# One-hots of three table pairs over odd rows and an odd width, low parts in pieces of 256, and two small moves

**Profile.** How to read it: one execution, slowest core, us unless ns; L and a number is a source line. 1 busy time by engine, 2 the same in 40 slices (tenths; PEclk the granted TensorE clock), 3 DMA queues, 4 the chain that set the end, 5 groups by cost and what they waited for, 6 DMA issues and landing times.

```text
span 388.8 us, 10410 instructions
## 1 busy us (share of the span) xinstructions
PE 343.2 (88%) x4277; PEld 332.8 (86%) x4277; DVE 254.7 (65%) x598; ACT 180.8 (47%) x383; POOL 277.5 (71%) x268
## 2 busy tenths in 40 slices
PE   0559627997799999999999999999999999999987
PEld 0559616996699998999899989999899989999887
DVE  5477545994379753994399565985299457944353
ACT  2434733426352464428363465337352646246453
POOL 6888877877777777777777777877777777777000
PEclk9988875999999999999999999999999999999999
DMA  7997642834234523643253423552253434452000
GB/s 183 248 240 185 217 124 55 209 83 158 82 91 125 163 56 83 141 141 96 80 124 95 160 58 97 134 167 56 83 134 97 147 83 97 118 166 52 20 3 1
DMA packets 39227, 45.21 MB, mean 116 GB/s; under 512 B 26348, under 2 KB 30597, under 8 KB 38157
## 3 DMA queue, kind: packets, MB, share of 16 engines
q1 hardware_dynamic: 30861, 27.50, 26.0%
q0 software_dynamic: 8320, 17.06, 16.4%
HBM read 39.68 MB, written 4.85 MB: 115 GB/s over the span
## 4 chain that ended last, share of the span: by engine, by line
POOL 62%; issue 19%; PE 15%; ACT 2%; DMA 1%; DVE 0%; POOLq 0%
POOL emb L418 62%; PE misc_ps L533 4%; PE hot_ps L448 3%; PE dots_ps L448 2%; PE dots_ps L489 1%; PE hot_ps L489 1%; PE hot_ps L533 1%; PE turn_ps L533 1%; PE misc_ps L588 1%; PE turn_ps L467 1%; ACT dots L717 1%; DMA emb<-tbl,index 1%; DMA index<-ids_tiles 0%; ACT embT L717 0%; PE dots_ps L533 0%
## 5 line engine op out<-in xcount | busy, mean ns | idle before, releaser
L418 POOL DMA_INDIRECT emb<-tbl,index x260 | 276.7, 1064 | 80.7 <-issue 79.0
L884 DVE TENSOR_SCALAR onehot<-ids_cast,row_id 125x512 fp32r<-125x512 int32 x326 | 148.2, 511 | 3.9 <-DMA ids_cast<-ids_hot 3.5
L448 PE MATMUL hot_ps<-onehot,hot_hi 125*128 125x256 f32 x256 | 66.1, 296 | 16.8 <-DVE hot_lo L857 12.7
L448 PEld LDWEIGHTS hot_ps<-onehot,hot_hi 125*128 125x128 f32 x256 | 51.5, 201 | 17.3 <-issue 12.6
L448 PE MATMUL hot_ps<-onehot,hot_lo 125*128 125x256 f32 x256 | 64.9, 291 | 0.0
L448 PE MATMUL dots_ps<-onehot,hot_hi 125*128 125x256 f32 x256 | 62.3, 284 | 1.6 <-DVE onehot L884 1.6
L448 PE MATMUL dots_ps<-onehot,hot_lo 125*128 125x256 f32 x256 | 62.1, 283 | 0.0
L467 PE MATMUL turn_ps<-ident,emb 128*128 128x128 f32 x260 | 39.9, 284 | 18.7 <-DMA emb<-tbl,index 14.8
L717 ACT ACTIVATE embT<-turn_ps 128x512 f32<-128x512 f32 (+1 forms) x64 | 38.9, 643 | 36.3 <-PE turn_ps L467 36.2
L853 DVE COPY dots<-hot_ps 32x208 f32<-32x208 f32 x60 | 21.9, 365 | 46.5 <-PE hot_ps L489 45.1
L717 ACT ACTIVATE embT<-hot_ps 128x256 f32<-128x256 f32 x46 | 26.1, 678 | 55.9 <-PE hot_ps L448 55.9
(11 more groups left out here) (129 smaller groups left out, 554.9 us busy)
## 6 DMA issues: line engine op xcount, KB each, us to landing
ids_cast<-ids_hot SPq DMA_DIRECT2D x8, 1024.0 KB, 4.9
spill<-dots SPq DMA_DIRECT2D x28, 169.0 KB
emb<-tbl,index POOLq DMA_INDIRECT x260, 2.5
ids_cast<-ids_hot SPq DMA_DIRECT2D x10, 256.0 KB, 3.4
dots<-tbl SPq DMA_DIRECT2D x3, 448.0 KB
pairs_all<-tbl SPq DMA_DIRECT2D x3, 448.0 KB
dense<-dense_t SPq DMA_DIRECT2D x9, 128.0 KB, 2.1
h<-tbl SPq DMA_DIRECT2D x2, 448.0 KB
```

The lines of the kernel that those rows point to most:

```text
L418: pool.indirect_dma_start(emb[:, t, n * D:(n + 1) * D], None, tables[table], bass.IndirectOffsetOnAxis(index[:, t, table:table + 1], 0)).t ...
L448: mm = nc.tensor.matmul(ps[:, 0:HALF], table[:, c * D:(c + 1) * D], onehot[0:HOT_K, (at + c) % RING, u, :], start=(c == 0 and side == 0), ...
L884: nc.vector.tensor_scalar(onehot[0:HOT_K, chunk % RING, :, :], ids, row_id[0:HOT_K, row:row + 1], None, ALU.is_equal).then_inc(onehot_read ...
```

**Old kernel.**

| what | value |
|---|---|
| median of three runs | 393.63 us |
| the profiled execution's own time, its span | 390.62 us, 388.8 us |
| busy: TensorE, VectorE, ScalarE, GpSimd | 343.2, 254.7, 180.8, 277.5 us |
| chain that ended last: gathers (line 418), issue, TensorE | 62%, 19%, 15% of the span |
| gathers: number, shortest / median / longest | 260, 940 / 947 / 2317 ns, with about 0.30 us between |
| one-hots: number, shortest / median / longest | 326, 365 / 478 / 731 ns |
| first and last start of a gather | 3.4 us, 358.1 us |

**Task.**

```python
e = jnp.stack([tbl_0[ids[:, 0]], ..., tbl_25[ids[:, 25]]], axis=1)      # 2048 x 26 x 128
sd = jnp.einsum('bfd,bd->bf', e, r_dense_features)
ss = jnp.einsum('bfd,bgd->bfg', e, e)
iu, ju = jnp.triu_indices(26, k=1)
z = jnp.concatenate([r_dense_features, sd, ss[:, iu, ju]], axis=1)
h = jnp.concatenate([z, r_dense_features], axis=1)                      # 2048 x 607
h = jnp.maximum(h @ W_top1 + b_top1, 0.0)
h = jnp.maximum(h @ W_top2 + b_top2, 0.0)
y = h @ W_top3
```

**Modification.** The row numbers of pairs 1, 2 and 3 (of 0 to 4) are laid out as 3 rows of 172 of which 171 are read, and their one-hots are written as 513 columns; TensorE reads the first 512. Pairs 0 and 4 keep 512 columns. The buffers get a few columns more. The low parts of tables and weights are subtracted in pieces of 256 columns. One product of the second layer moves ahead of the last turns of the tile, and in the last half ScalarE drains the second layer after the dots.

```diff
+ROW3 = 171
+IDS = 3 * (ROW3 + 1)
+SPLIT_PAIRS = (1, 2, 3)
...
-        ids_cast = sb("ids_cast", [128, (NH + NB) * HALF], i32)
+        ids_cast = sb("ids_cast", [128, (NH + NB) // 2, IDS], i32)
...
-        onehot = sb("onehot", [128, RING, 2, HALF], f32r)
+        onehot = sb("onehot", [128, RING, 2 * HALF + 2], f32r)
...
-                                                  onehot[0:HOT_K, (at + c) % RING, u, :],
+                                                  onehot[0:HOT_K, (at + c) % RING, u * HALF:(u + 1) * HALF],
...
-                    turn_and_layer2(k, 0, p, 1)
+                    turn_and_layer2(k, 0, p, 2)
...
-                    dots_out(k, 1, {1: lambda: layer2_out(q)})
+                    dots_out(k, 1)
+                    layer2_out(q)
...
-                rest(jobs[j][4], data, jobs[j][3]).then_inc(split_lo, 1)
+                for at in range(0, jobs[j][2], 256):
+                    part = slice(at, min(at + 256, jobs[j][2]))
+                    out = rest(jobs[j][4][:, part], data[:, part], jobs[j][3][:, part])
+                out.then_inc(split_lo, 1)
...
-                    ids = ids_cast[0:HOT_K, 2 * j * HALF:(2 * j + 2) * HALF].rearrange("p (u n) -> p u n", u=2)
-                    nc.vector.tensor_scalar(onehot[0:HOT_K, chunk % RING, :, :], ids, row_id[0:HOT_K, row:row + 1],
-                                            None, ALU.is_equal).then_inc(onehot_ready, 1)
+                    if j in SPLIT_PAIRS:
+                        ids = ids_cast[0:HOT_K, j, :].rearrange("p (a b) -> p a b", a=3)[:, :, 0:ROW3]
+                    else:
+                        ids = ids_cast[0:HOT_K, j, 0:2 * HALF]
+                    out = onehot[0:HOT_K, chunk % RING, 0:2 * HALF + (j in SPLIT_PAIRS)]
+                    nc.vector.tensor_scalar(out, ids, row_id[0:HOT_K, row:row + 1], None, ALU.is_equal)\
+                      .then_inc(onehot_ready, 1)
```

More of the change, by code:

```diff
@@ L290, in load_ids @@
             def load_ids(half, first, last):
-                src = ids_hot[bass.ds(half, 1), first * HALF:last * HALF]
-                return sp.dma_start(ids_cast[:, first * HALF:last * HALF],
-                                    bass.AP(src.tensor, src.offset, [[0, 128], [1, (last - first) * HALF]]))
+                a, b = first // 2, last // 2
+                src = ids_hot[bass.ds(half, 1), a * IDS:b * IDS]
+                return sp.dma_start(ids_cast[:, a:b, :], bass.AP(src.tensor, src.offset, [[0, 128], [1, (b - a) * IDS]]))
             def load_cast(part, half):
@@ L1073 @@
     ids_tiles = ids.transpose(1, 4, 0, 2, 3, 5).reshape(TILE, 2 * NHALF, TABLES)
-    ids_hot = ids[..., LOOK].transpose(0, 2, 5, 3, 4, 1).reshape(NHALF, (NH + NB) * HALF)
+    ids_hot = ids[..., LOOK].transpose(0, 2, 5, 3, 4, 1).reshape(NHALF, (NH + NB) // 2, 2 * HALF)
+    ids_hot = _np.pad(ids_hot, ((0, 0), (0, 0), (0, IDS - 2 * HALF)))
+    for j in SPLIT_PAIRS:
+        ids_hot[:, j] = _np.pad(ids_hot[:, j, 0:3 * ROW3].reshape(NHALF, 3, ROW3), ((0, 0), (0, 0), (0, 1))).reshape(NHALF, IDS)
+    ids_hot = ids_hot.reshape(NHALF, -1)
     dense = a["r_dense_features"].reshape(NHALF // 2, SPG, 2, GPH, D).transpose(0, 2, 4, 1, 3).reshape(NHALF, D, HALF)
```

**Forecast.** GpSimd's gather queue and TensorE were taken to bound the kernel together. Gains of 12 to 13 us, less 3 us in the halves and 1 us at the start, left 8 to 9 us: 384.5 us, range 377 to 392 us.

**Outcome.** Change in run time: +3.9%.

The changed kernel takes 406.36 us (median of 4 runs, 405.24 to 407.26) against 392.45 us for the kernel before (4 runs): a ratio of 1.0392, interval 1.0335 to 1.0449. It is slower by 3.9%. The ratio is taken over the fast runs alone; the two medians, over all runs, are 13.9 us apart, a ratio of 1.0354. The profiled execution has a span of 405.5 us against 388.8 us, so 16.7 us are to be found.

The account below looks back on a forecast made before the run.

Parts of the forecast that it names:

- odd rows and an odd width: One-hots of 513 columns: VectorE should handle one column a cycle and leave GpSimd's gathers alone.
- the slower one-hots cost 0.4 us a half: TensorE's use of the odd one-hots: slower writing by VectorE was charged 0.4 us a half, 3 us together.
- The distance was put at 0.60 us: VectorE's odd one-hots: 513 columns should take about 0.60 us, against 0.48 us before.
- the lead was counted as seven chunks or 3.4 us: VectorE's one-hots ahead of TensorE: seven chunks, 3.4 us, should nearly absorb 2.9 us of lateness over 24 chunks.
- 24 of 42 one-hots stop delaying gathers: Five steady halves: about 1.5 us a half, limited by TensorE's 0.9 us to give; 4 us in all.
- the pieces of 256 give 6 us at the start: Low parts at the start: a gather gets in between; 6 us back of TensorE's 11.6 us of waits for gathers.
- 1 us for slower one-hots: Start of the kernel: a charge of 1 us because the odd one-hots get slower.
- the half with 4.8 us of TensorE idle gives 2 to 3 us: One half in which TensorE idles for 4.8 us: 2 to 3 us should come back.
- TensorE has only about 1 us a half to give: Steady halves: TensorE is busy for 41.79 of 42.7 us, so at most 0.9 us a half can be gained.
- The way to slower that was named: Odd one-hots take 0.70 us or more, still delay gathers; TensorE waits 2.5 us a half; near 403 us; slower: chance 0.07.

**Why the prediction was wrong.**

The main cause is that the odd one-hots make VectorE late, and the lateness costs twice. First, TensorE waits for one-hots: its look-up, the stretch of a half in which it multiplies them, takes 22.7 us instead of 20.4 us. Second, a late VectorE runs the 512-column one-hots of the last pair without a pause, and in the second to seventh half one gather is held there for 4.3 to 6.5 us, so that the rest of the half took up to 25.7 us (22.9 us in the half shown) where 21.0 us is possible. With only four short copies a half put into that run the kernel took 398.05 us instead of 406.36 us: 8.3 us of the 13.9 us between the two medians are the held gathers. What remains, 1.25% over the kernel before (interval 0.8% to 1.7%), is the pace, net of what freed gathers give back. With all one-hots at 512 columns and the other parts of the change kept it took 392.55 us, the time of before.

- **That odd rows and an odd width make VectorE do one column a cycle and leave gathers alone: right.** They were 0.655 us apart, against about 0.40 us for 512 columns with nothing to wait for (ten in 3.96 us), and a gather beside them took 0.94 us instead of 1.15 us. The Trainium skill, "VectorE: DVE Perf Modes", section "What auto-detection actually checks", says that a one-source operation in SBUF gets the two-port rate if the outermost sizes of source and destination are both even or equal; 3 rows against 513 columns are neither, and the trace agrees.
- **That the slower one-hots cost 0.4 us a half: wrong, they cost 2.3 us.** This is the step that failed first. The distance was put at 0.60 us from 256-column subtractions 0.33 us apart, although twice 0.33 us is already 0.66 us; 0.655 us was measured, so 24 odd one-hots come 4.2 us late and not 2.9 us. And the lead was counted as seven chunks or 3.4 us, which would have covered the 2.9 us altogether, but VectorE starts a half's one-hots late: at 247.60 us in a half whose look-up began at 246.33 us, and just as late in the kernel before (241.26 against 239.98 us). An estimate from these starts and distances, with 11 chunks at TensorE's 0.48 us at the end, is 1.27 + 24 x 0.655 + 11 x 0.48 = 22.3 us, near the 22.7 us measured. The lateness was under-counted and the lead over-counted, and once the lead is used up every further microsecond is a wait.
- **That 24 of 42 one-hots stop delaying gathers and so give 1.5 us a half: wrong, the total time of the gathers rose by 12.4 us.** This is the other step that failed. The odd one-hots did leave the gathers alone, but the forecast counted only how many one-hots disturb. What decides is whether VectorE pauses between those that do. Before, it waited for a free place in the ring, its one-hots came at TensorE's pace, and a gather beside them lost 0.2 us. With the second and third pair alone odd, there were fewer odd one-hots and a look-up of only 21.3 us, but eighteen unpaused ones behind them: a gather was held 7.84 us, and the kernel took 415.7 us in its one run, the slowest of all.
- **That the pieces of 256 give 6 us at the start, against 1 us for slower one-hots: right for the gathers, wrong for the time.** The last gather of the first half started 5.5 us earlier (52.91 instead of 58.37 us, and 53.51 us with the odd one-hots taken out), although eight pieces in a row held one for 3.61 us. But TensorE came later: eight odd one-hots took 5.32 us instead of 3.25 us, the products of the first tile began 5.3 us later (43.01 to 48.30 us), and those of the second only 0.7 us earlier (62.33 to 61.64 us). With the odd one-hots taken out, the second tile began at 58.47 us, 3.9 us earlier than before, and the time was still the same, as the gathers set the halves after it.
- **That the half with 4.8 us of TensorE idle gives 2 to 3 us: wrong.** From the start of its look-up to the next it took 43.98 us instead of 43.62 us (67.68 to 111.66 us, against 68.20 to 111.82 us).
- **That TensorE has only about 1 us a half to give on the gathers' side: about right.** Without held gathers the rest of a half fell from 22.3 to 21.0 us. With the odd one-hots moved to the fourth and fifth pair this gain, and that of the first two halves, outweighed a look-up of 21.3 us, and the kernel took 387.52 us, 1.85% faster than before (interval 1.2% to 2.5%).
- **The way to slower that was named** (one-hots of 0.70 us that still delay gathers, 403 us) had the size nearly right and half of the mechanism: TensorE did wait for about 2.3 us a half. But the odd ones delay no gather; the even ones behind them do. That 403 us lies near 406.36 us is partly luck, as the wait for one-hots alone left the kernel at 398.05 us.

**What to carry to other kernels.**

When one engine feeds another through a ring, a slower producer costs little until its lead is used up, and all of the difference after that; so put the slow pieces where the lead is largest, and work out the lead from the traced starts of both engines. Instructions that hold up another engine hurt by how long they run without a pause: before removing some of them, ask whether what paused the others will still be there. Here moving odd one-hots from the second to fourth pair (24 a half) to the fourth and fifth (18 a half) turned a loss of 3.9% into a gain of 1.85%.

**What was unexpected of the hardware.**

A gather that meets a run of back-to-back 512-column comparisons can be held through many instructions, 4.59 us through ten of them and 7.84 us through eighteen, each time until 0.1 us after the last had ended. With copies of 0.16 us among the ten the longest gather there took 1.7 us. The Trainium skill, "SBUF — State Buffer", section "Who interferes with whom", describes an exclusive lock for the length of one instruction; the trace agrees that the gather is blocked rather than slowed, as both ended with the run of comparisons, and here the hold lasted over many instructions in a row.

Subtractions with two inputs in SBUF hold gathers too: eight pieces of 256, in 2.8 us, held a gather for 3.61 us. The same section says that an operation with two SBUF inputs contends with a GpSimd instruction that reads SBUF; a gather that reads its row numbers there would be one, but no run here shows which access it was that waited.
